# Graph layer with a layer norm: tiles in groups of four, two transpose banks and new order lists

**Profile.** One profiled execution on the slowest core, in us unless ns is written; L12 is line 12 of the kernel. 1 busy time (PEld: TensorE's weight loads), 2 busy tenths in 40 slices (PEclk: granted clock), 3 DMA queues, 4 the chain that ended last, 5 costly groups with the idle time before them and its releaser, 6 DMA issues.

```text
span 419.4 us, 4227 instructions
## 1 busy us (share of the span) xinstructions
PE 381.2 (91%) x1600; PEld 308.8 (74%) x1600; DVE 244.6 (58%) x435; ACT 118.4 (28%) x186; POOL 23.6 (6%) x59
## 2 busy tenths in 40 slices
PE   3696699998999878998799999999999999999993
PEld 2575488776887756886588788888888888888882
DVE  1643638775739496679539952663444555555454
ACT  3443431315332112121326432222222112222210
POOL 0011101111031111002200000000000000000000
PEclk9998699999999988999899999999999999999999
DMA  7999139992799999430100000130111111111102
GB/s 233 337 346 186 52 107 245 315 184 72 213 218 279 272 243 308 152 100 25 52 26 0 2 0 2 50 101 2 50 50 52 50 50 52 50 51 51 34 31 86
DMA packets 68659, 49.54 MB, mean 118 GB/s; under 512 B 50848, under 2 KB 59040, under 8 KB 66720
## 3 DMA queue, kind: packets, MB, share of 16 engines
q1 hardware_dynamic: 68640, 49.29, 46.5%
HBM read 45.09 MB, written 4.19 MB: 118 GB/s over the span
## 4 chain that ended last, share of the span: by engine, by line
PE 64%; DVE 17%; DMA 6%; ACT 5%; issue 4%; SPq 3%; POOL 0%; ACTq 0%; DVEq 0%
PE bank L897 14%; PE bank L899 14%; PE bank L898 14%; PE bank L846 7%; PE bank L849 7%; PE bank L843 6%; DVE strip L539 5%; DVE SL L588 3%; DVE AT L536 3%; DMA col<-in_adj 2%; ACT SH L391 2%; DMA AT<-in_adj 2%; SPq L250 2%; DMA xr<-in_x 2%; PE bank L805 2%
## 5 line engine op out<-in xcount | busy, mean ns | idle before, releaser
L897 PE MATMUL bank<-UH,ATH 128*128 128x512 f32 x256 | 100.8, 394 | 0.4 <-DVE ATL L738 0.4
L899 PE MATMUL bank<-UH,ATL 128*128 128x512 f32 x256 | 100.7, 393 | 0.0
L898 PE MATMUL bank<-UL,ATH 128*128 128x512 f32 x256 | 100.5, 393 | 0.0
L738 DVE TENSOR_TENSOR ATL<-AT,ATH 128x512 fp32r<-128x512 f32 (+1 forms) x48 | 40.3, 867 | 77.2 <-ACT ATH L432 77.2
L432 ACT ACTIVATE ATH<-AT 128x512 fp32r<-128x512 f32 (+1 forms) x48 | 35.4, 768 | 84.1 <-PE bank L899 84.1
L897 PEld LDWEIGHTS bank<-UH,ATH 128*128 128x128 f32 x256 | 49.1, 192 | 11.0 <-DVE ATL L738 0.8
L588 DVE TENSOR_TENSOR SL<-strip,SH 128x1024 fp32r<-128x1024 f32 (+1 forms) x32 | 38.5, 1203 | 31.6 <-ACT SH L391 31.2
L849 PE MATMUL bank<-ZHr,SL 128*128 128x512 f32 x128 | 52.8, 413 | 4.4 <-DVE SL L588 4.4
L899 PEld LDWEIGHTS bank<-UH,ATL 128*128 128x128 f32 x256 | 49.1, 192 | 10.4
L898 PEld LDWEIGHTS bank<-UL,ATH 128*128 128x128 f32 x256 | 49.1, 192 | 10.2
L843 PE MATMUL bank<-ZHs,SH 128*128 128x512 f32 x117 | 48.2, 412 | 7.7 <-ACT ZHs L405 7.5
(11 more groups left out here) (66 smaller groups left out, 281.4 us busy)
## 6 DMA issues: line engine op xcount, KB each, us to landing
strip<-in_adj SPq DMA_DIRECT2D x15, 1024.0 KB, 8.1
AT<-in_adj SPq DMA_DIRECT2D x24, 512.0 KB, 9.2
xr<-in_x SPq DMA_DIRECT2D x32, 256.0 KB, 2.9
out<-outr SPq DMA_DIRECT2D x16, 256.0 KB, 2.0
col<-in_adj SPq DMA_DIRECT2D x3, 1024.0 KB, 10.0
strip<-in_adj SPq DMA_DIRECT2D x4, 512.0 KB, 9.3
col<-in_adj SPq DMA_DIRECT2D x4, 256.0 KB, 5.0
strip<-in_adj SPq DMA_DIRECT2D x4, 256.0 KB, 5.3
```

The source lines that it names most:

```text
L738: ins = nc.vector.tensor_tensor(half_place(ATL[i % 2], lo, hi, groups), src, half_place(ATH[i % 2], lo, hi, groups).bitcast(F32), ALU.subt ...
L897: nc.tensor.matmul(bank[:, :], wh, UH[:, k, :], start=opens and n == 0, stop=False)
L898: nc.tensor.matmul(bank[:, :], wh, UL[:, k, :], start=False, stop=False)
L899: last = nc.tensor.matmul(bank[:, :], wl, UH[:, k, :], start=False, stop=ends)
```

**Starting point.**

| what | value |
|---|---|
| median of three runs (lowest, highest) | 419.74 us (418.32, 422.92) |
| the profiled execution | 421.51 us |
| its span, first to last instruction | 419.4 us |
| PE busy | 381.2 us (91%) of 1600 matmuls and transposes |
| DVE busy | 244.6 us (58%) |
| ACT busy | 118.4 us (28%) |
| mean granted TensorE clock | 0.973 of full speed |
| share of the 16 DMA engines in the span | 46.5% |

**Task.**

```python
A_c = A                                        # A is adj
adj_n = adjacent_mat((A_c + A_c.T) * 0.5)      # adds I, scales rows and columns by deg ** -0.5
y = adj @ adj_n                                # Coefficient2 is adj too
y = y @ x
x = _layernorm(x + y, axis=-1)                 # over 512 columns
```

**Patch.**

- **Groups of four in eights.** Tiles 4 to 15 come in groups of four (`load_block`): runs of 128 columns (512 bytes), in two parts of 1024 rows, four transfers of 512 KB for each part. A tile of a group takes runs of eight of every 32 rows and columns. `turn(t, part)` is called twice for a tile. `s_high` and `s_low` write SH and SL sorted by tile (`sorted_pieces`), so the weights of every tile lie one element apart; a half of kind 0 takes two instructions of 512 elements in place of one of 1024. `half_pieces` does the same for ATH and ATL, in two instructions for each half column.
- **Early steps.** Steps 0 to 2 use six banks (`early_step`), banks 6 and 7 take the transposes of tiles 1 to 3 in turn, and these banks' share is done after that (`late_banks`). All four batches of a tile go ahead of the step before it. KH and KL are gone; SH and SL have four slots for the first eight steps and two after them.
- **x** is loaded to where ZL will be, in seven slots instead of six; a load waits until the step that last reads the slot is done.
- **Segments** have a new order, and tiles 8 and 9 to 11 are loaded once. `load_block(8)` no longer waits for step 4 by itself, but stands behind `load_x(7)`; `load_block(12)` waits for step 15, `load_x(12)` for step 20.
- **Order lists** of ACT and DVE are new. `add_part(2)` is mixed with the turns of tiles 12 to 15.
- **While TensorE waits for the first column block** it transposes the identity (`busy`): ten times at the start, six after each of the first three batches, 36 after the fourth.

```diff
+R = 8
-    PAIRS = range(NATURAL, NB, 2)
-    SEGMENTS = [(0, [0, 1, 2, 3]), (1, [0, 1, 2, 3, 4, 5, 6, 7]), (0, [4, 5, 6, 7, 8, 9, 10, 11, 12, 13]),
-                (1, [12, 13, 8, 9, 10, 11, 14, 15]), (0, [14, 15])]
+    SEGMENTS = [(0, [0, 1, 2, 3]), (1, [0, 1, 2, 3, 4, 5, 6, 7]), (0, [4, 5, 6, 7, 8, 9, 10, 11]),
+                (1, [9, 10, 11, 8, 12, 13, 14, 15]), (0, [13, 14, 15, 12])]
+    STRIP_SLOT = [2, 3, 0, 1] * 3 + [3, 0, 1, 2]
+    S_SLOT = [s % 4 if s < HB else s % 2 for s in range(S_END)]
+    Z_TILES = [0, 1, 2, 3, 4, 5, 6, 7, 8, 9, 10, 11, 8, 12, 13, 14, 15, 12]
...
+        def own_rows(ap, t):
+            if t < NATURAL:
+                return ap[t * P:(t + 1) * P, :]
+            rows = ap[group_of(t) * P:(group_of(t) + 4) * P, :]
+            return rows.rearrange("(x k i) c -> k x i c", k=4, i=R)[t % 4]
+        def turned_rows(t, c0=0, c1=N):
+            area = AT[:, group_of(t) * N:(group_of(t) + 4) * N]
+            return area.rearrange("p (y k i) -> p k y i", k=4, i=R)[:, t % 4, c0 // R:c1 // R, :]
...
+        def sorted_pieces(s, buf):
+            v = s_half(s)
+            if STEPS[s][1] == 0:
+                lo, hi = slice(0, HALF // 2), slice(HALF // 2, HALF)
+                return [(v[:, lo], buf[:, lo]),
+                        (v[:, hi].rearrange("p (x k i) -> p x k i", k=4, i=R),
+                         buf[:, hi].rearrange("p (k x i) -> p x k i", k=4, i=R))]
+            return [(v.rearrange("p (x k i) -> p x k i", k=4, i=R), buf.rearrange("p (k x i) -> p x k i", k=4, i=R))]
+        def weights(buf, half, b):
+            n = b if half == 0 else b % 4 * 2 + b // 4
+            return buf[:, n * P:(n + 1) * P]
+        def z_slot(k):
+            return k % 4 if k < HB else 4 + (k - HB) % 3
+        def turning_bank(t, n):
+            return banks[n] if t == 0 else banks[LATE_BANKS[n % 2]]
...
         def half_weights(buf, k):
-            first, size = pair_of(k)
-            lo = (first % 8) * P
-            return buf[:, lo:lo + size * P].rearrange("p (i k) -> p k i", k=size)[:, k - first, :]
+            return buf[:, k % HB * P:(k % HB + 1) * P]
...
+            def load_block(first, part):
+                rows = slice(part * HALF, (part + 1) * HALF)
+                for q in range(4):
+                    c0 = first * P + P * q
+                    dst = AT[Q * q:Q * (q + 1), first * N:(first + 4) * N].rearrange(
+                        "p (b e) -> p b e", e=P)[:, part * HALF // Q:(part + 1) * HALF // Q, :]
+                    src = adj[rows, c0:c0 + P].rearrange("(b r) c -> r b c", r=Q)
+                    sp.dma_start(dst, src).then_inc(block_in[first, part], 16)
...
             def load_x(k):
+                t, slot = Z_TILES[k], z_slot(k)
+                if z_before(k) is not None:
+                    sp.wait_ge(prod_done, step_end(z_before(k)))
+                sp.dma_start(XZ[slot][:, :], own_rows(x, t)).then_inc(xz_in[slot], 16)
...
-            load_pair(4)
+            load_block(4, 0)
+            load_block(4, 1)
             load_strip(4)
             load_x(4)
             load_strip(5)
             load_x(5)
-            load_pair(6)
             load_strip(6)
             load_x(6)
             load_strip(7)
             load_x(7)
-            sp.wait_ge(prod_done, step_end(SEG_START[1]))
-            sp.wait_ge(zl_done, EARLY_X)
-            load_pair(8)
+            sp.wait_ge(tr_copied, CHUNKS * NATURAL)
+            load_block(8, 0)
+            load_block(8, 1)
...
+            sp.wait_ge(prod_done, step_end(Z_LAST[7]))
+            load_block(12, 0)
             load_x(11)
+            load_block(12, 1)
+            load_x(12)
             load_strip(12)
...
-            def turn(t):
-                dve.wait_ge(block_in[t - t % 2], 64)
-                v = turned_rows(t, 0, N).rearrange("p (b r) -> p b r", r=Q)
-                nc.vector.transpose(v, v).then_inc(turned, 1)
+            def turn(t, part):
+                dve.wait_ge(block_in[group_of(t), part], 64)
+                v = turned_rows(t, part * HALF, (part + 1) * HALF)
+                nc.vector.transpose(v, v).then_inc(turned[t], 1)
...
             def s_low(s):
+                for (src, low), (_, high) in zip(sorted_pieces(s, SL[slot]), sorted_pieces(s, SH[slot])):
+                    ins = nc.vector.tensor_tensor(low, src, high.bitcast(F32), ALU.subtract)
...
+            s_low(19)
+            turn(12, 0)
+            turn(13, 0)
             z_low(11)
-            turn(12)
-            s_low(19)
+            turn(14, 0)
+            add_part(2, 0)
+            s_low(20)
+            add_part(2, 1)
+            turn(15, 0)
+            add_part(2, 2)
+            add_part(2, 3)
+            add_part(2, 4)
+            s_low(21)
+            add_part(2, 5)
+            add_part(2, 6)
+            turn(12, 1)
+            add_part(2, 7)
+            turn(13, 1)
+            turn(14, 1)
+            s_low(22)
+            turn(15, 1)
...
+            def busy(count):
+                for _ in range(count):
+                    nc.tensor.transpose(banks[5][:, 0:P], ident[:, :], ident[:, :])
+            busy(10)
+            for n in range(CHUNKS):
+                transpose_batch(0, n)
+                busy(6 if n < CHUNKS - 1 else 36)
+            pe.wait_ge(tr_copied, CHUNKS)
+            transpose_batch(1, 0)
+            transpose_batch(1, 1)
+            early_step(0, ["high"])
+            transpose_batch(1, 2)
+            transpose_batch(1, 3)
+            early_step(0, ["z low", "s low"])
+            for t in range(2, NATURAL):
                 for n in range(CHUNKS):
                     transpose_batch(t, n)
+                early_step(t - 1, ["high", "z low", "s low"])
+            pe.wait_ge(tr_copied, CHUNKS * NATURAL)
+            for s in range(EARLY):
+                late_banks(s)
+            for s in range(EARLY, S_END):
                 step(s)
```

More of the change, by code:

```diff
@@ L642, in _ @@
+            add_diagonal(1)
+            degree(1)
+            s_low(1)
+            z_low(1)
+            sum_rows(2)
+            add_diagonal(2)
+            degree(2)
+            s_low(2)
+            z_low(2)
+            sum_rows(3)
+            add_diagonal(3)
+            degree(3)
+            s_low(3)
+            z_low(3)
             s_low(4)
-            keep_low(NATURAL - 1)
             s_low(5)
-            turn(4)
+            s_low(6)
+            turn(4, 0)
+            turn(5, 0)
@@ L692, in _ @@
+            turn(15, 1)
+            z_low(12)
             sum_rows(12)
-            invert_root(12)
-            turn(13)
-            z_low(12)
-            s_low(20)
+            s_low(23)
+            degree(12)
+            add_diagonal(12)
             sum_rows(13)
-            invert_root(13)
-            s_low(21)
             z_low(13)
-            s_low(22)
-            for b in range(HB):
-                add_part(2, b)
-            s_low(23)
-            sum_again(0)
+            degree(13)
@@ L716, in _ @@
-            sum_again(3)
-            s_low(26)
-            turn(15)
-            sum_rows(15)
-            s_low(27)
-            z_low(17)
-            invert_root(15)
-            z_low(18)
-            s_low(28)
-            z_low(19)
-            s_low(29)
-            s_low(30)
-            for b in range(HB):
-                add_part(3, b)
+            s_low(27)
+            add_part(3, 0)
+            s_low(28)
+            add_part(3, 1)
+            add_part(3, 2)
+            add_part(3, 3)
@@ L730, in _ @@
+            add_part(3, 4)
+            add_part(3, 5)
+            add_part(3, 6)
+            s_low(29)
+            add_part(3, 7)
+            s_low(30)
+            z_low(17)
             s_low(31)
```

563 lines of the change are left out of this document (267 added, 296 removed).

**Effect.** Run time went down by 6.4%.

The changed kernel takes **394.16 us** (median of 4 runs, 391.38 to 396.32) against 421.33 for the kernel before on the same chip (4 runs, 418.32 to 423.51): a ratio of 0.936, 95% interval 0.926 to 0.945. Forecast were 383, in a range of 376 to 398. The profiled execution has a span of 394.5 us and a time of 396.32, the longest of the four.

What follows compares the result with a forecast made beforehand. Matmul pace was taken to bound stage 2, pace plus PE waits stage 1. 47 us to step 4, 155.3 for steps 4 to 31, 174.1 for stage 2 and 6.5 at the end gave 382.9 of span: 383 us, range 376 to 398.

Steps and rivals of the forecast that it cites:

- Pace: Both stages: contiguous weights make 1152 matmuls start 0.2267 instead of 0.2333 us apart, 7.6 us, half in each stage.
- Early stage: Work before step 4: sums of tiles 1 to 3 start earlier, step 4 at 47 us instead of 57.4.
- the forecast's own link: Early stage: 4.7 us from a sum's start to its tile's first matmul, plus 0.2, and about 1.3 to `z_low`'s end.
- The fillers: Identity transposes before tile 1 raise the clock, ending near 15; the rival that they don't: 390 us, chance 8%.
- Eights on DVE: DVE reads and writes in eights at no cost; the rival of slow eights: kernel at 444 us, chance 7%.
- Blocks: Loads of column blocks: a part's four transfers take 6 to 11 us; 11 taken, as for paired ones filling 32 partitions.
- Stage 2 and tail: Stage 2 takes 174.1 us instead of 178.9; layer norm and output at the end stay at 6.5.
- Waits in steps 4 to 31: Later stage 1: 3 us of PE waits in all, 155.3 us for the stretch instead of 176.6.
- the forecast's own signs of being wrong: Slow half turns or `s_high`; `s_low` waits from step 8; block or strip 12 waits; late, slow tile 1 transposes.
- the walk of the loads: Steps 4 to 31: block 4 at 43 and 54, tile 4's sum at 60, `s_low(8)` by 65, strip 12 at 146.
- The rival of DVE's list: Steps 4 to 31: DVE, 79% busy in hand-written order, brings waits back; 391, up to 398 us; chance 18%.
- The ends: Whole kernel: the forecast's own extremes for its sum, 378 and about 389 us.

Runs made afterwards that it cites:

- E4: The kernel before, with every tile's weights read as contiguous columns (columns of paired tiles mixed): 414.87 us, ratio 0.986 to the kernel before.
- E7: The changed kernel with the four transpose batches of tiles 2 and 3 put behind the early matmuls of the step before: 400.64 us, ratio 0.950.
- E3: The changed kernel without the fillers (`busy` issues no transposes of the identity): 392.1 us, ratio 0.933 to the kernel before.
- E8: The changed kernel with blocks loaded across 128 partitions (eight runs of 512 bytes each) instead of 32 partitions: 386.52 us, ratio 0.918.
- E1: The changed kernel with strips of tiles 4 to 15 loaded as 128 consecutive rows instead of runs of eight: 384.46 us, ratio 0.914.
- E6: The changed kernel with new DVE, ACT and SP lists (some `s_low`, additions and strips 12 to 15 moved earlier), strips unsplit: 387.01 us, ratio 0.920.
- E11: E2 with each strip's eight transfers in plain order 0 to 7: 391.37 us, ratio 0.929 to the kernel before.
- E2: The changed kernel with each strip loaded by eight transfers of 16 rows, order 0, 4, 1, 5, 2, 6, 3, 7: 387.21 us, ratio 0.921.

**Why the prediction was right, and where it missed.**

Between the two profiled executions 24.9 us of span went: 11.0 ahead of step 4, 9.2 in steps 4 to 31 and 4.7 in stage 2. Of the 9.2, 3.5 are pace (155.8 to 152.3); which part of the change took away the other 5.7 us of waits no run shows.

- *Pace:* right. 0.2267 us from start to start wherever PE neither waits nor runs at the lower clock; E4 shows that the step of two was the cause, 3.9 us of stage 2 against 3.8.
- *Early stage:* right to 0.6 us, sums within 0.6. E7 shows what carried it: the batches ahead of the matmuls, worth 12.1 us at step 4, more than the 8.5 of the forecast's own link, since without them two spells at the lower clock come on top. The fillers did raise the clock, as forecast, but E3 shows them worth 1.4 us at step 4 and nothing that can be told at the end. The Trainium skill (TensorE: Matmul & The Clock Gate, Part 4: PE-mode transpose) says that transposes do not count as busy for the clock; here 36 of them took 4.09 us, 0.11 each as at the full clock, with nothing but transposes before them, so the trace disagrees.
- *Eights on DVE:* right, 1221 ns and 2291 ns as without a step.
- *Blocks:* right at the end chosen, 2.5 us for 512 KB, as the paired ones took. E8 fits the reason that the forecast gave, the 32 partitions: over 128 they come 1.8 us apart.
- *Stage 2 and tail:* right, 174.24 and 6.45.
- *Waits in steps 4 to 31:* mis-sized, and that is the whole miss: 15.0 us instead of 3, against 11.6 us between the spans (394.5 and 382.9). Two of the forecast's own signs of being wrong came with it: PE waits for `s_low` from step 8 on, and strip 12 is waited for. The one wait that it had in the lists, the change of banks at step 20, cost 0.9 us instead of 1.7. The step that failed is the walk of the loads. It priced the blocks but gave the strips no time of their own: it put the sum of tile 4 at 60 from block 4 alone, and said nothing of strips 5 to 7. Strip 5 cannot be issued before step 4 ends, at 51.88, and behind the blocks it then takes until 67.6 to land, since tiles in eights read their strips in runs of eight, at 229 GB/s where consecutive rows come at 291 and strip 5 is there at 65.1 (E1). So the sums of tiles 4 to 6 start at 61.97, 67.64 and 73.29, with `z_low(4)` and `s_low(8)` behind the second of them; the forecast had `s_low(8)` done by 65. For strip 12 the walk had the right holder (`load_x(12)`) but only 6 us of landing; it took 10, from a step that was late itself.
- *The rival of DVE's list* named 391 to 398, and the time lies there, yet it is not that rival as it was put: nothing made DVE too full, and with the lists untouched E1 comes to 384.46. Places in lists have a share all the same. The forecast's reason against the rival, each `s_low` done 2 to 5 us before its step, held only while each strip was there when its sum came up; E6 takes 7 us away by the lists alone, the most of it at step 23, and there by SP's list of loads rather than DVE's. How the 10 us of steps 8 and 23 divide between transfer and list has no answer, since either cure takes most of them. That the time lies within the range is luck in this respect: its upper part was there for another mechanism.
- *The ends:* the forecast's own upper end of "about 389" is not the sum of its terms' ends; with step 4 at 54 alone the sum gives 390, with 163 us for steps 4 to 31 alone 391.
- *What stays open:* why one transfer with runs of eight moves slowly. E11 points to the partitions that are written at one time, since only the order of the eight transfers differs from E2; but that order also changes which rows are read at one time, later strips of E11 were quicker than the theory has it, and why runs of four escape was not tried.

**What to carry to other kernels.**

When a change regroups tiles, every load that follows the grouping gets a new access pattern: price each of them from a transfer of that very pattern, or as unknown from both sides, and not only the one that the change is about. In a list written by hand, that of the loads as much as that of an engine, look for work that stands behind a wait which it does not need; it costs nothing while the data is early, and can cost the whole wait as soon as the data is late. Compare medians before you compare single profiles: two executions of one kernel differed here by 5 us. A gain ahead of a stage that waits for loads is worth at the end only what these loads let through.
